# Another order for VectorE's program in a pipelined token tower

## The chip, the cores and the metric

One core of a Trainium2 chip runs the kernel. The metric is the device time of one execution in microseconds, the median of several.

## The reference

For each of 32 clips of 40000 samples: frames of 100 samples with a hop of 160 (250 tokens), a windowed Fourier transform as a matmul, mel energies, logarithm, and an embedding to C = 192 features (h0). Then four blocks, each added to its input and each behind a layernorm over the 192 features:

```python
h = tok(x)                                  # 32 x 250 x 192
h = h + attention_64_queries(layernorm(h))  # 64 queries on the other 186 tokens, transposed, projected
h = h + top2_of_8_experts(layernorm(h))     # router, softmax, two experts weighed per token
h = h + attention_250(layernorm(h))         # normalised over the clip; queries, keys, values
h = h + top1_of_8_ffn(layernorm(h))         # switch, one-hot mask, gelu, second layer, times probability
```

The experts of the second block are all computed for all tokens and combined with weights that are zero for all but two; the hidden layer of the last block is computed for all eight and masked by the one-hot row.

## The kernel before

Every engine runs a program of its own, a function `step(j, par, clip)` called for j = 0 to 37 by `run` (L284). Stage S of the work does clip j - STAGES[S] in step j (L83): A, L (frames to h0) with distance 0, B (first attention) 1, C (router) and X (expert combination) 2, N (statistics over the clip) 3, D (second attention) 4, E (switch and hidden layer) 5, O (output) 6. So a step works on seven clips at once, and steps 6 to 31 have all stages. Steps 8 to 31 are a hardware loop over pairs of steps, the others are written out. A clip's 250 tokens lie as two halves (t) of T = 125 partitions; PSUM has one bank a stage, and two for the experts (bank_x[0], bank_x[1]).

All order is written by hand: within an engine the order of the `step` function's lines, between engines and between dependent operations of one engine a semaphore and `wait_ge`. DVE's own waits go to one counter, `ve_own` (L275), or to ve_weigh, ve_pair and others. `settled(dve)` (L304) puts a no-operation behind a wait.

PE's step (L794 on) in its order: transposes of frames, y2, y0, y1; the output matmuls of O (L843 to L849); the transform (L854), scores of B (L861), mel (L871); queries and keys of D; **the router of C** (L752, into bank_c); transposes of y3; experts 0 and 1 into bank_x; mix of B (L906); scores of D (L917); **the switch matmuls of E** (L752, bank_e), which wait for ve_y3s; the embedding (L937, L939); **experts 2**; values; **transposes of hot** (L955); experts 3; the hidden layer's first half (L759); the projection of B (L985); transposes of probs_d (L993); experts 4, 5; the hidden layer's second half; mix of D (L1014 to L1016); experts 6, 7. `experts(x_, xp, g)` writes expert pair g // 2 for half g % 2 into bank_x[g % 2], and from g = 2 on waits for ve_combined to reach 8 x + g - 1:

```python
                if g >= 2 or old(x_, 1):
                    pe.wait_ge(ve_combined, 8 * x_ + g - 1)
```

so experts 2 waits for the first of DVE's two operations at L1081 of `combine(x_, xp, 0)`. `combine` (L1067) does four operations: for t = 0, 1 the pair's first expert times its weight plus the sum so far (L1076, ve_pair), and then for t = 0, 1 the second expert (L1081, ve_combined).

DVE's step in its order: `low_parts` of D and of C (the low halves of the split 16-bit operands, L1043 on all 128 partitions and L1044 from partitions 64 to 127); normalize y3 (L1063); route_scaled (L1121), route_prob (L1124) and out_sb (L1133) of O; log_s of A (L1140, written to partitions 64 to 103); of C top (L1147), neg_top (L1149), top_at (L1152), pick_hot (L1157); qk_tl of D (L1164); of C denom (L1169), denom1 (L1173), rdenom (L1176), pick_w (L1178), pick_mix (L1183), mix_w (L1187); `low_parts` of E; combine 0; neg_max of D (L1205); of E best, neg_best, best_at and hot (L1213 to L1226); of B rsum_b (L1233), mix_b (L1237, and L1240 from partitions 64 to 127); `statistics` 0 (bn_stats L1050, bn_aggr L1057); values_l; combine 1; clip_var_eps, clip_rvar; h1 (L1269) and statistics 1; probs_tl (L1277); combine 2; normalize y1; rsum_d, h3 (L1295) and statistics 3; combine 3; statistics 2.

ACT does, around these places and in this order: qk_th (L595), top_exp (L601, waits for neg_top), the copies y_s and y_g of E (L606, L607; the second gives ac_y3g), y2 (L616), h0 (L625), probs_d (L634), values_h (L640). POOL, which the change leaves as it is, waits for out_sb, copies h2 to h3 (L446) and adds y0 to h0 (L454), makes the layernorms' reciprocal deviations from the moments (L414, L418), and units_l (L485, L489).

## Time and profile before

| | us |
|---|---|
| median of 3 runs (834.24 to 835.88) | 835.58 |
| the profiled execution | 837.11 |
| its span, first to last instruction | 835.3 |
| PE busy in the span | 769.1 |
| DVE busy in the span | 705.1 |
| ACT, POOL busy in the span | 551.9, 315.8 |
| mean granted clock of TensorE, share of full speed | 0.982 |

An execution is the span and 1.8 us around it. The profiled one is 1.5 us above the median. The rows of the trace name an instruction by its start in the span, its duration, engine, line, operation and operands (out<-in, with buffer numbers left out); several of a kind in a row stand together as x2, with the time from the first one's start to the last one's end. What stands in square brackets is the engine's idle time before it and what ended it. PE's operations overlap, so the next one starts well before the end of the last. DVE's overlap too, by less.

### The profile page before, as it was taken

How to read it: one execution, taken by the hardware profiler on the slowest of the kernel's cores; microseconds unless marked ns; L12 is line 12 of the kernel's file. 1: busy time of each engine (PE TensorE's matmuls, PEld its weight loads, DVE VectorE, ACT ScalarE, POOL GpSimd, SP SyncE). 2: the span in 40 equal slices, each digit the busy share in tenths (PEclk: the TensorE clock that was granted, in tenths of full speed). 3: DMA queues.
4: the chain of work that ended last, by engine and by line, in shares of the span. 5: the costliest groups of instructions: out<-in, count | busy, mean ns of one | idle time of the engine just before them, and what ended most of it. 6: DMA issues, size and time to landing. Idle time of an engine off the chain costs nothing.

```text
span 835.3 us, 20818 instructions
## 1 busy us (share of the span) xinstructions
PE 769.1 (92%) x6420; PEld 681.7 (82%) x6420; DVE 705.1 (84%) x2711; ACT 551.9 (66%) x1316; POOL 315.8 (38%) x663
## 2 busy tenths in 40 slices
PE   5397999999999999999999999999999999999865
PEld 3275888888998888888898888888889888888754
DVE  1278899999999999999999999999999999998641
ACT  4346376766777776676676777676677777656653
POOL 2114344334443444334444434433444444433321
PEclk9999899999999999999999999999999999999995
DMA  3200000000000000000000000000000000000000
GB/s 98 71 6 11 1 1 16 15 17 15 15 7 7 14 14 14 14 14 14 14 12 3 13 14 14 14 14 14 14 14 4 10 14 14 9 10 11 11 14 15
DMA packets 19306, 12.86 MB, mean 15 GB/s; under 512 B 9224, under 2 KB 18816, under 8 KB 19274
## 3 DMA queue, kind: packets, MB, share of 16 engines
q1 hardware_dynamic: 19274, 12.47, 5.7%
q8 instruction: 16, 0.26, 0.1%
q14 instruction: 16, 0.13, 0.1%
HBM read 6.32 MB, written 6.14 MB: 15 GB/s over the span
## 4 chain that ended last, share of the span: by engine, by line
PE 46%; DVE 36%; issue 10%; DMA 3%; ACT 3%; DVEq 1%; POOL 1%; SPq 1%; ACTq 0%; POOLq 0%
PE bank_x L752 13%; PE bank_c L759 8%; DVE h L1076 4%; DVE h L1081 3%; DMA expert_f<-in_expert_w 3%; DVE y_s L1044 2%; DVE stats L1050 2%; DVE y L1063 2%; PE bank_b L985 2%; DVE neg_max L1205 2%; PE bank_d L759 2%; DVE qk_tl L1164 2%; PE bank_e L955 2%; DVE h L1295 2%; PE bank_d L993 2%
## 5 line engine op out<-in xcount | busy, mean ns | idle before, releaser
L752 PE MATMUL bank_x<-expert_h,y_s 128*125 128x384 f16 x1024 | 214.3, 332 | 4.2 <-DVE h L1081 4.2
L414 POOL TENSOR_SCALAR var_eps<-moments 125x2 f32<-125x2 f32 x128 | 30.3, 237 | 370.4 <-DVE moments L1057 254.2
L752 PEld LDWEIGHTS bank_x<-expert_h,y_s 128*125 128x125 f16 x1024 | 133.8, 138 | 31.1 <-DVE h L1081 10.1
L1076 DVE SCALAR_TENSOR_TENSOR h<-bank_x,mix_w,h 125x192 f32<-125x192 f32 x256 | 94.2, 408 | 3.0 <-PE bank_x L752 1.4
L418 POOL TENSOR_TENSOR rdev<-var_eps,minus_half 125x2 f32<-125x2 f32 x128 | 91.1, 712 | 10.7
L1081 DVE SCALAR_TENSOR_TENSOR h<-bank_x,mix_w,h 125x192 f32<-125x192 f32 x256 | 93.8, 408 | 0.0
L1050 DVE BATCH_NORM_STATS2 stats<-h 125x6 f32<-125x192 f32 x256 | 79.4, 352 | 6.5 <-ACT h L625 2.1
L752 PE MATMUL bank_x<-expert_h,y_g 97*125 97x384 f16 x256 | 84.9, 332 | 0.0
L759 PE MATMUL bank_c<-y_s,w_h 128*128 128x250 f16 x512 | 74.0, 273 | 4.8 <-ACT units_h L660 3.4
L759 PEld LDWEIGHTS bank_c<-y_s,w_h 128*128 128x128 f16 x512 | 50.3, 103 | 13.5 <-ACT units_h L660 4.3
L625 ACT ACTIVATE h<-bank_a 125x384 f32<-125x384 f32 x32 | 15.7, 490 | 63.4 <-PE bank_a L939 63.4
L1063 DVE TENSOR_SCALAR y<-h,moments,rdev 125x192 f32<-125x192 f32 x128 | 49.9, 430 | 4.1 <-POOL rdev L418 3.1
L843 PE MATMUL bank_e<-w_h,units_h 128*125 128x192 f16 x256 | 48.8, 250 | 1.2 <-ACT units_h L678 1.2
L844 PE MATMUL bank_e<-w_l,units_h 128*125 128x192 f16 x256 | 48.5, 249 | 0.0
L1057 DVE BATCH_NORM_AGGREGATE moments<-stats 125x2 f32<-125x6 f32 x256 | 31.7, 165 | 16.7
L485 POOL TENSOR_TENSOR units_l<-units,units_h 128x500 f16<-128x500 f32 x32 | 36.4, 1136 | 22.4 <-ACT units_h L660 22.4
L678 ACT ACTIVATE units<-bank_c 128x500 f32<-128x500 f32 x32 | 18.8, 587 | 37.5 <-PE bank_c L759 37.5
L489 POOL TENSOR_TENSOR units_l<-units,units_h 128x500 f16<-128x500 f32 x32 | 38.8, 1211 | 11.5 <-ACT units_h L678 11.5
L683 ACT ACT_TABLE_LOAD x33 | 42.3, 1283 | 0.6
L759 PE MATMUL bank_d<-xn_s,qk_h 128*128 128x250 f16 x320 | 39.9, 271 | 2.8 <-DVE xn_s L1044 2.8
L634 ACT ACTIVATE probs_d<-bank_d,neg_max 125x250 f32<-125x250 f32 x64 | 29.4, 464 | 19.2 <-DVE neg_max L1205 19.2
L652 ACT ACT_TABLE_LOAD x32 | 41.1, 1283 | 0.6
(220 smaller groups left out, 2280.9 us busy)
## 6 DMA issues: line engine op xcount, KB each, us to landing
out<-out_sb SPq DMA_DIRECT2D x32, 187.5 KB
frame_sb<-in_x SPq DMA_DIRECT2D x32, 97.7 KB
expert_f<-in_expert_w SPq DMA_DIRECT2D x1, 768.0 KB
expert_f<-in_expert_w SPq DMA_DIRECT2D x1, 582.0 KB
w_sb<-in_w SPq DMA_DIRECT2D x1, 384.0 KB
w_f<-in_w SPq DMA_DIRECT2D x1, 256.0 KB
w_f<-in_w SPq DMA_DIRECT2D x1, 210.0 KB
wv_f<-in_wv SPq DMA_DIRECT2D x1, 192.0 KB, 28.2
```

The lines of the kernel that those rows point to most:

```text
L418: pool.tensor_tensor(rdev[k][:, :], var_eps[k][:, :], minus_half[0:T, :], ALU.pow).then_inc(po_rdev[k], 1)
L489: pool.tensor_tensor(units_l[:, 2:4, :], units[:, 2:4, :], units_h[:, 2:4, :], ALU.subtract).then_inc(po_units, 1)
L652: act.preload_act_table(ACT.Gelu)
L683: act.preload_act_table_set("natural_log_exp_and_others")
L752: last = pe.matmul(out_ap, a_, w_, start=(n == 0), stop=(n == len(five) - 1))
L759: last = pe.matmul(out_ap, w_, a_, start=(n == 0), stop=(n == len(five) - 1))
L843: pe.matmul(out_ap, units_h[:, u, half(t)], w2_h[:, u, :], start=(u == 0), stop=False)
L844: pe.matmul(out_ap, units_h[:, u, half(t)], w2_l[:, u, :], start=False, stop=False)
L1050: dve.bn_stats(stats[k][:, t, :], src[:, t, :]).then_inc(ve_own, 1)
L1063: last = dve.tensor_scalar(dst[:, t, 0:C], src[:, t, :], moments[k][:, t, 0:1], rdev[k][:, t:t + 1], ALU.subtract, ALU.mult)
L1076: dve.scalar_tensor_tensor(h2[xp][:, t, :], bank_x[t][0:T, 0:C], mix_w[xp][:, t, 2 * pair:2 * pair + 1], so_far[:, t, :], ALU.mult, ALU.ad ...
L1081: dve.scalar_tensor_tensor(h2[xp][:, t, :], bank_x[t][0:T, C:2 * C], mix_w[xp][:, t, 2 * pair + 1:2 * pair + 2], h2[xp][:, t, :], ALU.mult ...
```

## The change

VectorE's program is written in another order; the operations and their results stay the same. `low_parts` is split into low_head and low_tail, `statistics` into bn and aggregate, `combine` into combine_first and combine_second, and other operations stand between the parts. The counter ve_own gives way to one semaphore for each of these results (their declarations are left out below). A new order follows for route_scaled and route_prob, top, neg_top and pick_hot, qk_tl, low_parts of E, the reciprocal and mix_b of B, neg_max, statistics 0, 1 and 3, h1 against clip_rvar, and rsum_d. The other engines' programs are untouched.

```diff
     last.then_inc(s_split, 1)
-def low_parts(bank, parts):
+def low_head(bank, parts):
     dve.tensor_tensor(parts[:, 2, :], bank[:, 0:TOKENS], parts[:, 0, :], ALU.subtract)
+def low_tail(bank, parts):
     return dve.tensor_tensor(parts[0:KB, 1, :], bank[KB:128, TOKENS:2 * TOKENS],
                              parts[KB:128, 1, :], ALU.subtract)
-def statistics(k, src, b, own):
-    for t in range(2):
-        dve.bn_stats(stats[k][:, t, :], src[:, t, :]).then_inc(ve_own, 1)
-    dve.wait_ge(ve_own, own + 2)
+def bn(k, src, t):
+    dve.bn_stats(stats[k][:, t, :], src[:, t, :]).then_inc(ve_bn[k], 1)
+def aggregate(k, b):
+    dve.wait_ge(ve_bn[k], 2 * b + 2)
     if old(b, 1):
...
     return last
-def combine(x_, xp, pair):
+def combine_first(x_, xp, pair):
     so_far = h2[xp] if pair else h1[xp]
...
                                  ALU.mult, ALU.add).then_inc(ve_pair, 1)
+def combine_second(x_, xp, pair):
+    done = 8 * x_ + 2 * pair
     for t in range(2):
...
     lp, bp, cp, xp, dp, ep, op = ((par + STAGES[s]) % 2 for s in "LBCXDEO")
-    own = own_before(j)
     if first(j, 0):
...
         dve.wait_ge(s_load["attention"], LOADED["attention"])
+    if o is not None:
+        dve.wait_ge(ac_route_exp, 2 * o + 2)
+        dve.tensor_scalar(route_scaled[:, :], route_sum[:, :], OUT_SCALE, None,
+                          ALU.mult).then_inc(ve_scaled, 1)
     if d is not None:
         dve.wait_ge(ac_xnt, d + 1)
-        low_parts(bank_d, xn_s).then_inc(ve_xnt, 1)
+        low_head(bank_d, xn_s)
+    if o is not None:
+        dve.wait_ge(ve_scaled, o + 1)
+        dve.reciprocal(route_prob[:, :], route_scaled[:, :]).then_inc(ve_prob, 1)
+    if d is not None:
+        low_tail(bank_d, xn_s).then_inc(ve_xnt, 1)
     if c is not None:
         dve.wait_ge(ac_y1g, c + 1)
-        low_parts(bank_c, y1_s[cp]).then_inc(ve_y1s, 1)
+        low_head(bank_c, y1_s[cp])
+        low_tail(bank_c, y1_s[cp]).then_inc(ve_y1s, 1)
     if e is not None:
...
     if o is not None:
-        dve.wait_ge(ac_route_exp, 2 * o + 2)
-        dve.tensor_scalar(route_scaled[:, :], route_sum[:, :], OUT_SCALE, None,
-                          ALU.mult).then_inc(ve_own, 1)
-        dve.wait_ge(ve_own, own + 1)
-        dve.reciprocal(route_prob[:, :], route_scaled[:, :]).then_inc(ve_own, 1)
-        own = own + 2
-        dve.wait_ge(ve_own, own)
+        dve.wait_ge(ve_prob, o + 1)
         dve.wait_ge(pe_out, o + 1)
...
         last.then_inc(ve_out, 1)
+    if c is not None:
+        dve.wait_ge(pe_router, c + 1)
+        settled(dve)
+        for t in range(2):
+            dve.max(top[:, t, :], bank_c[0:T, t * EXPERTS:(t + 1) * EXPERTS]).then_inc(ve_top_found, 1)
     if a is not None:
...
     if c is not None:
-        dve.wait_ge(pe_router, c + 1)
-        settled(dve)
-        for t in range(2):
-            dve.max(top[:, t, :], bank_c[0:T, t * EXPERTS:(t + 1) * EXPERTS]).then_inc(ve_own, 1)
-        dve.wait_ge(ve_own, own + 2)
+        dve.wait_ge(ve_top_found, 2 * c + 2)
         dve.tensor_scalar(neg_top[:, :], top[:, :, 0], -1.0 / EXPERT_SCALE, None,
...
             dve.max_index(top_at[:, t, :], top[:, t, :],
-                          bank_c[0:T, t * EXPERTS:(t + 1) * EXPERTS]).then_inc(ve_own, 1)
-        own = own + 4
-        dve.wait_ge(ve_own, own)
+                          bank_c[0:T, t * EXPERTS:(t + 1) * EXPERTS]).then_inc(ve_top_index, 1)
+    if d is not None:
+        dve.wait_ge(ac_qk, d + 1)
+        dve.scalar_tensor_tensor(qk_tl[:, :, :], halves(bank_d, 128, TOKENS), clip_rvar[:, :],
+                                 qk_th[:, :, :], ALU.mult, ALU.subtract).then_inc(ve_qk, 1)
+    if c is not None:
+        dve.wait_ge(ve_top_index, 2 * c + 2)
         dve.tensor_tensor(pick_hot[:, :, :, :],
...
                           ALU.is_equal).then_inc(ve_pick, 1)
-    if d is not None:
-        dve.wait_ge(ac_qk, d + 1)
-        dve.scalar_tensor_tensor(qk_tl[:, :, :], halves(bank_d, 128, TOKENS), clip_rvar[:, :],
-                                 qk_th[:, :, :], ALU.mult, ALU.subtract).then_inc(ve_qk, 1)
-    if c is not None:
         dve.wait_ge(ac_top_exp, 2 * c + 2)
...
                                  ALU.mult, ALU.add).then_inc(ve_weigh, 1)
+    if e is not None:
+        dve.wait_ge(ac_y3g, e + 1)
+        low_head(bank_e, y3_s)
+    if c is not None:
         dve.wait_ge(ve_weigh, 5 * c + 1)
...
                           ALU.mult).then_inc(ve_weigh, 1)
+    if e is not None:
+        low_tail(bank_e, y3_s).then_inc(ve_y3s, 1)
+    if c is not None:
         dve.wait_ge(ve_weigh, 5 * c + 2)
         dve.reciprocal(rdenom[:, :], denom1[:, :]).then_inc(ve_weigh, 1)
+    if b is not None:
+        dve.wait_ge(pe_mix_b, b + 1)
+        dve.reciprocal(rsum_b[:, :], bank_b[:, C:C + 1]).then_inc(ve_rsum_b, 1)
+    if c is not None:
         dve.wait_ge(ve_weigh, 5 * c + 3)
...
                           ALU.mult).then_inc(ve_weigh, 1)
+    if b is not None:
+        dve.wait_ge(ve_rsum_b, b + 1)
+        dve.tensor_scalar(mix_b[0:QUERIES, :, 0:QUERIES],
+                          bank_b[0:QUERIES, 0:C].rearrange("q (r i) -> q i r", i=3)[:, 0:3:2, :],
+                          rsum_b[0:QUERIES, :], None, ALU.mult)
+    if c is not None:
         dve.wait_ge(ve_weigh, 5 * c + 4)
...
                           ALU.mult).then_inc(ve_weigh, 1)
+    if b is not None:
+        dve.tensor_scalar(mix_b[QUERIES:128, 0, 0:QUERIES], bank_b[QUERIES:128, 1:C:3],
+                          rsum_b[QUERIES:128, :], None, ALU.mult).then_inc(ve_mix_b, 1)
+    if c is not None:
         dve.wait_ge(ve_weigh, 5 * c + 5)
...
                           ALU.add).then_inc(ve_mix_w, 1)
-    if e is not None:
-        dve.wait_ge(ac_y3g, e + 1)
-        low_parts(bank_e, y3_s).then_inc(ve_y3s, 1)
+    if d is not None:
+        dve.wait_ge(pe_scores_d, d + 1)
+        for t in range(2):
+            last = dve.tensor_reduce(neg_max[:, t:t + 1], bank_d[0:T, t * TOKENS:(t + 1) * TOKENS],
+                                     AX_X, ALU.max, negate=True)
+        last.then_inc(ve_max_d, 1)
     if x_ is not None:
...
         dve.wait_ge(ve_mix_w, x_ + 1)
-        combine(x_, xp, 0)
-    if d is not None:
-        dve.wait_ge(pe_scores_d, d + 1)
-        for t in range(2):
-            last = dve.tensor_reduce(neg_max[:, t:t + 1], bank_d[0:T, t * TOKENS:(t + 1) * TOKENS],
-                                     AX_X, ALU.max, negate=True)
-        last.then_inc(ve_max_d, 1)
+        combine_first(x_, xp, 0)
+        combine_second(x_, xp, 0)
+    if l is not None:
+        dve.wait_ge(ac_h0, l + 1)
+        bn(0, h0[lp], 0)
     if e is not None:
...
         for t in range(2):
-            dve.max(best[:, t, :], bank_e[0:T, t * EXPERTS:(t + 1) * EXPERTS]).then_inc(ve_own, 1)
-        dve.wait_ge(ve_own, own + 2)
+            dve.max(best[:, t, :], bank_e[0:T, t * EXPERTS:(t + 1) * EXPERTS]).then_inc(ve_best_found, 1)
+    if l is not None:
+        bn(0, h0[lp], 1)
+    if e is not None:
+        dve.wait_ge(ve_best_found, 2 * e + 2)
         dve.tensor_scalar(neg_best[:, :], best[:, :, 0], -1.0, None, ALU.mult).then_inc(ve_best, 1)
...
             dve.max_index(best_at[:, t, :], best[:, t, :],
-                          bank_e[0:T, t * EXPERTS:(t + 1) * EXPERTS]).then_inc(ve_own, 1)
-        own = own + 4
-        dve.wait_ge(ve_own, own)
+                          bank_e[0:T, t * EXPERTS:(t + 1) * EXPERTS]).then_inc(ve_best_index, 1)
+    if l is not None:
+        aggregate(0, l)
+    if e is not None:
+        dve.wait_ge(ve_best_index, 2 * e + 2)
         dve.tensor_tensor(hot[:, :, 0:64].rearrange("p t (i n) -> p t i n", i=2)[:, :, :, 0:EXPERTS],
...
                           ALU.not_equal).then_inc(ve_hot, 1)
-    if b is not None:
-        dve.wait_ge(pe_mix_b, b + 1)
-        dve.reciprocal(rsum_b[:, :], bank_b[:, C:C + 1]).then_inc(ve_own, 1)
-        own = own + 1
-        dve.wait_ge(ve_own, own)
-        dve.tensor_scalar(mix_b[0:QUERIES, :, 0:QUERIES],
-                          bank_b[0:QUERIES, 0:C].rearrange("q (r i) -> q i r", i=3)[:, 0:3:2, :],
-                          rsum_b[0:QUERIES, :], None, ALU.mult)
-        dve.tensor_scalar(mix_b[QUERIES:128, 0, 0:QUERIES], bank_b[QUERIES:128, 1:C:3],
-                          rsum_b[QUERIES:128, :], None, ALU.mult).then_inc(ve_mix_b, 1)
-    if l is not None:
-        dve.wait_ge(ac_h0, l + 1)
-        statistics(0, h0[lp], l, own)
-        own = own + 2
     if d is not None:
...
     if x_ is not None:
-        combine(x_, xp, 1)
+        combine_first(x_, xp, 1)
+        combine_second(x_, xp, 1)
     if n is not None:
...
         dve.tensor_scalar(clip_var_eps[:, :], bank_a[:, 0:1], EPS, None, ALU.add).then_inc(ve_clip_var, 1)
+    if b is not None:
+        dve.wait_ge(pe_proj_b, b + 1)
+        dve.wait_ge(po_h1, b + 1)
+        dve.tensor_tensor(h1[bp][0:QUERIES, 0, :], bank_b[0:QUERIES, 0:C], h0[bp][0:QUERIES, 0, :],
+                          ALU.add).then_inc(ve_h1, 1)
+    if n is not None:
         dve.wait_ge(ve_clip_var, n + 1)
...
     if b is not None:
-        dve.wait_ge(pe_proj_b, b + 1)
-        dve.wait_ge(po_h1, b + 1)
-        dve.tensor_tensor(h1[bp][0:QUERIES, 0, :], bank_b[0:QUERIES, 0:C], h0[bp][0:QUERIES, 0, :],
-                          ALU.add).then_inc(ve_h1, 1)
         dve.wait_ge(ve_h1, b + 1)
-        statistics(1, h1[bp], b, own)
-        own = own + 2
+        for t in range(2):
+            bn(1, h1[bp], t)
     if d is not None:
...
                           ALU.subtract).then_inc(ve_probs_t, 1)
+    if b is not None:
+        aggregate(1, b)
     if x_ is not None:
-        combine(x_, xp, 2)
+        combine_first(x_, xp, 2)
+        combine_second(x_, xp, 2)
+    if d is not None:
+        dve.wait_ge(ac_probs_d, 2 * d + 2)
+        dve.reciprocal(rsum_d[:, :], sum_d[:, :]).then_inc(ve_rsum_d, 1)
     if b is not None:
...
     if d is not None:
-        dve.wait_ge(ac_probs_d, 2 * d + 2)
-        dve.reciprocal(rsum_d[:, :], sum_d[:, :]).then_inc(ve_own, 1)
-        own = own + 1
-        dve.wait_ge(ve_own, own)
+        dve.wait_ge(ve_rsum_d, d + 1)
         dve.wait_ge(pe_mix_d, d + 1)
...
         last.then_inc(ve_h3, 1)
+    if x_ is not None:
+        combine_first(x_, xp, 3)
+    if d is not None:
         dve.wait_ge(ve_h3, d + 1)
-        statistics(3, h3[dp], d, own)
-        own = own + 2
+        for t in range(2):
+            bn(3, h3[dp], t)
     if x_ is not None:
-        combine(x_, xp, 3)
+        combine_second(x_, xp, 3)
+    if d is not None:
+        aggregate(3, d)
+    if x_ is not None:
         dve.wait_ge(ve_combined, 8 * x_ + 8)
-        statistics(2, h2[xp], x_, own)
-        own = own + 2
+        for t in range(2):
+            bn(2, h2[xp], t)
+        aggregate(2, x_)
     if isinstance(j, int) and j in SPLITS:
...
                                  ALU.mult, ALU.subtract).then_inc(s_split, 1)
-OWN = {"L": 2, "B": 1 + 2, "C": 4, "X": 2, "D": 1 + 2, "E": 4, "O": 2}
```

## Rows read from the trace of the kernel before

**Rows 1.** The page, section on busy time and its share of the span
```profile
PE 769.1 (92%) x6420; PEld 681.7 (82%) x6420; DVE 705.1 (84%) x2711; ACT 551.9 (66%) x1316; POOL 315.8 (38%) x663
```

**Rows 2.** Who waited for whom, 124 to 735 us: us in total, times, longest
```profile
PEld bank_e L752 <- DVE y_s L1044: 14.3, 26, 0.8
...
PEld bank_x L752 <- DVE h L1081: 4.3, 26, 0.2
```

**Rows 3.** Timeline of PE, 433.5 to 442.6 us: start, duration, operation
```profile
434.78 0.20 PE L752 MATMUL bank_c<-router_h,y_g 97*125 97x8 f16 x1
...
438.56 0.27 PE L917 MATMUL bank_d<-xn_s,qk_tl 128*125 128x250 f16 x1
439.20 0.40 PE L752 MATMUL bank_e<-switch_h,y_s 128*125 128x8 f16 x4 [0.38 <-DVE y_s L1044]
...
440.30 0.86 PE L752 MATMUL bank_x<-expert_h,y_s 128*125 128x384 f16 x4
...
442.23 0.46 PE L955 MATMUL bank_e<-ident_sb,hot 125*105 125x125 f32 x2
```

**Rows 4.** Timeline of DVE, 434.2 to 443 us
```profile
434.42 0.41 DVE L1140 TENSOR_TENSOR log_s<-log_mel,log_s 40x250 f16<-40x250 f32 x1
435.08 0.25 DVE L1147 MAX8 top<-bank_c 125x8 f32<-125x8 f32 x2 [0.26 <-PE bank_c L752]
435.37 0.75 DVE L1149 TENSOR_SCALAR neg_top<-top 125x2 f32<-125x2 f32 x1
...
436.44 0.19 DVE L1157 TENSOR_TENSOR pick_hot<-iota_sb,top_at 125x32 f32<-125x32 f32 x1
436.55 0.73 DVE L1164 SCALAR_TENSOR_TENSOR qk_tl<-bank_d,clip_rvar,qk_th 128x500 f16<-128x500 f32 x1
437.20 0.15 DVE L1169 SCALAR_TENSOR_TENSOR denom<-exp_sum,top_exp 125x2 f32<-125x2 f32 x1
...
437.59 0.17 DVE L1176 RECIPROCAL rdenom<-denom 125x2 f32<-125x2 f32 x1
437.79 0.16 DVE L1178 TENSOR_TENSOR pick_w<-top_exp,rdenom 125x4 f32<-125x4 f32 x1
...
438.30 0.41 DVE L1043 TENSOR_TENSOR y_s<-bank_e,y_s 128x250 f16<-128x250 f32 x1
438.72 0.42 DVE L1044 TENSOR_TENSOR y_s<-bank_e,y_s 64x250 f16<-64x250 f32 x1
439.18 0.74 DVE L1076 SCALAR_TENSOR_TENSOR h<-bank_x,mix_w,h 125x192 f32<-125x192 f32 x2
439.83 0.73 DVE L1081 SCALAR_TENSOR_TENSOR h<-bank_x,mix_w,h 125x192 f32<-125x192 f32 x2
440.49 0.73 DVE L1205 TENSOR_REDUCE neg_max<-bank_d 125x1 f32<-125x250 f32 x2
...
442.28 0.34 DVE L1237 TENSOR_SCALAR mix_b<-bank_b,rsum_b 64x128 f32<-64x128 f32 x1
442.64 0.29 DVE L1240 TENSOR_SCALAR mix_b<-bank_b,rsum_b 64x64 f32<-64x64 f32 x1
```

**Rows 5.** Timeline of ACT, 434.4 to 438.2 us
```profile
437.31 0.38 ACT L607 ACTIVATE y_g<-bank_e 64x250 f16<-64x250 f32 x1
```

**Rows 6.** Timeline of POOL, 433 to 437 us
```profile
435.16 0.93 POOL L454 TENSOR_TENSOR h<-h,y 125x384 f32<-125x384 f32 x1
```

**Rows 7.** Timeline of PE at 760.3 and at 789.3 us
```profile
760.30 0.56 PE L768 MATMUL bank_e<-ident_sb,y 125*128 125x125 f32 x2 [0.96 <-DVE out_sb L1133]
...
789.27 0.60 PE L759 MATMUL bank_c<-y_s,w_h 128*128 128x250 f16 x4 [1.09 <-ACT units_h L660]
```

**Rows 8.** Busy time by stretch: us, each engine's us (instructions), PEclk, DMA share, GB/s
```profile
760.40:763.80 3.40, 3.40 (x13) 2.68 (x14) 3.18 (x15) 2.40 (x8) 0.38 (x1) 0.50 0.20 59
...
785.00:812.00 27.00, 19.70 (x182) 16.19 (x180) 13.21 (x49) 17.74 (x38) 7.74 (x11) 1.00 0.03 8
```

**Rows 9.** The same view over the full steps
```profile
124.10:731.30 607.20, 597.20 (x5203) 539.67 (x5201) 564.03 (x2185) 433.20 (x1041) 252.70 (x520) 1.00 0.05 13
```

More of the change, by code:

```diff
@@ L274, in tower @@
         ve_moments = [sem(f"ve_moments{k}") for k in range(4)]
-        ve_own = sem("ve_own")
+        ve_bn = [sem(f"ve_bn{k}") for k in range(4)]
+        ve_scaled, ve_prob, ve_rsum_b, ve_rsum_d = (
+            sem(n) for n in ("ve_scaled", "ve_prob", "ve_rsum_b", "ve_rsum_d"))
+        ve_top_found, ve_top_index, ve_best_found, ve_best_index = (
+            sem(n) for n in ("ve_top_found", "ve_top_index", "ve_best_found", "ve_best_index"))
         po_shift = {k: sem(f"po_shift{k}") for k in (0, 2)}
@@ L1166, in step @@
                 if c is not None:
+                    dve.wait_ge(ve_top_index, 2 * c + 2)
+                    dve.tensor_tensor(pick_hot[:, :, :, :],
+                                      iota_sb[0:T, :].unsqueeze(1).unsqueeze(1).to_broadcast([T, 2, 2, EXPERTS]),
+                                      top_at[:, :, 0:2].unsqueeze(3).to_broadcast([T, 2, 2, EXPERTS]),
+                                      ALU.is_equal).then_inc(ve_pick, 1)
                     dve.wait_ge(ac_top_exp, 2 * c + 2)
@@ L1317, in step @@
                                              ALU.mult, ALU.subtract).then_inc(s_split, 1)
-            OWN = {"L": 2, "B": 1 + 2, "C": 4, "X": 2, "D": 1 + 2, "E": 4, "O": 2}
-            def own_before(j):
-                return before(OWN, j)
             run(dve, step)
```

4 lines of the change are left out of this document (removed).

## The prediction, made before the changed kernel was run

> **What bounds the kernel now.** I read the page first: PE is busy 92% of the span and DVE 84% [rows 1]. Neither figure names the bound, so I went to the view of who waits for whom over the full steps, those in which all stages are at work. PE never waits for the sum of DVE's work there, only at three places, each once a step: for y_s (L1044) and for the combination h (L1081) [rows 2], and for hot, made by L1226 [rows 3]. In PE's timeline of one step the reader sees where they lie: 0.38 us idle before the switch matmuls (439.20), a start of bank_x at 440.30, just after DVE's first L1081 (439.83 + 0.41 = 440.24), and the transposes of hot at 442.23, just after L1226 [rows 3, 4]. PE runs the rest without a hole, about 1.1 us of 23.35 are idle. The full steps, 26 of them, fill 124.1 to 731.3 us, 607.2 us or 23.35 each [rows 9].
>
> So the kernel is bound by a loop that goes through both engines: PE's router matmuls end (434.78 + 0.20 = 434.98; call this R), DVE runs its program from top (435.08) to the first L1081, PE may then start bank_x (R + 5.32), and the rest of PE's program leads to the next R [rows 3, 4]. What counts is not how much DVE does in a step but **how much stands between top and the first L1081**.
>
> **The change, part by part.** It removes no arithmetic. (1) Operations that waited for the one just before them now have another in between. In DVE's timeline an independent operation starts 0.08 us before the end of its predecessor (L1081 at 439.83, then L1205 at 440.49, a pair of 0.73 in 0.65), and one that waits for its predecessor starts 0.03 us after its end (L1176 at 437.59, 0.17 long, then L1178 at 437.79) [rows 4]. A wait on one's own predecessor thus costs 0.11 to 0.12 us, and some 20 go in a step, over 2 us of DVE's time. That time is worth only what lies in the loop.
>
> The Trainium skill, page "VectorE: DVE Perf Modes", section "The DRAIN you can't avoid", says that the next operation does not start before the pipe is empty and that the semaphore costs nothing. The rows above show the overlap, so they speak against it here; it is a rival below.
>
> (2) What moves into the stretch between top and L1081: log_s (L1140, before top now), the reciprocal of b and both mix_b operations (L1237, L1240), and the pair neg_max (L1205); all stand behind the first combination or before top now. Low_head and low_tail of e come a little earlier in it. A walk through the new order from R, durations from [rows 4]: top at R+0.10; two MAX8, 0.25; log_s starts 0.03 behind them at R+0.38 and takes 0.41; neg_top starts at R+0.82, takes 0.17 when nothing holds it, ends R+0.99. It takes 0.75 in the row, since POOL's addition ran until 436.09 [rows 6] and neg_top ended 0.03 behind it; with out_sb ending earlier against R this hold is gone or small (0 to 0.2). The four index reads 0.28, qk_tl 0.65, pick_hot 0.11, denom 0.08: DVE is ready for low_head(e) at R+2.02. But that needs y_g from ACT, which ended at 437.69, 1.57 us after neg_top's end at 436.12 [rows 4, 5]: R+2.56, start R+2.59. The half us of waiting takes back most of what the removed waits gave. Then low_head 0.33, denom1 0.18, low_tail 0.45 (0.42, and 0.03 before the next), rdenom 0.17, 0.03 and pick_w at R+3.75, with the reciprocal of b beside it; first mix_b at R+3.83 (0.34 less 0.08), pick_mix 0.20 (32 elements, as pick_hot), second mix_b 0.32, mix_w 0.09 (as short as rdenom, less the overlap): neg_max at R+4.70 and 0.65 for the pair; the pair L1076 0.65; the first L1081 starts R+6.00 and ends R+6.41. PE starts 0.06 later: R+6.47. Operations behind the ones that work on partitions 64 up (L1044, L1240) start 0.03 late in the rows instead of 0.08 early; no row shows whether the second one behind, of another memory, does so too. Between 0 and 0.2 us for two such places; I take 0.08, since both ends are as near, and get R+6.55.
>
> The Trainium skill's page "VectorE: DVE Perf Modes", section "Two Vector instructions with no wait between them", would hold both of them (each reads PSUM from another start quadrant than the last reader of PSUM did); by it PE starts at R+6.66.
>
> Against R+5.32 that is **1.23 us later**. The wait for y_s before the switch matmuls goes (low_tail(e) ends near R+3.5, PE is there at R+3.7), but PE only arrives earlier at bank_x: without its idle time it is ready at about R+4.6, and stands 1.9 us. Hot: from bank_x to its transposes 1.93 us now [rows 3]. The new order takes neg_max (0.65) and some own waits (0.12 each) out of DVE's part of that and puts two bn_stats and a pair of bn_aggr in, nearly the same amount; I take 0.13 given back, between nothing and the 0.2 or so that PE idles there. Net +1.1 us a step.
>
> (3) What else moves costs nothing, with its cover: at the end and the start of a step DVE has then more than a microsecond in hand. The last combination needs PE's last bank_x, so DVE starts its step only 0.2 to 0.5 us earlier against PE, low_tail of d and c and out_sb are done before PE asks, and DVE then idles about 1 us until R. That is where the removed waits end up. POOL is released by out_sb and by the moments, all a little earlier. y1 may be held longer by POOL's units_l, in a stretch where DVE must wait for mix_d anyway. SP's queue gets its store earlier. The extra semaphores cost nothing while the sequencer works beside an operation.
>
> (4) **The clock.** PE standing 1.9 us in every step is new. In the trace the granted clock fell to 0.50 (1.2 of 2.4 GHz) for 3.4 us after PE had been idle 0.96 us at 760.30, and rose again [rows 7, 8]. An idle of 1.09 us at 789.27 left it at 1.00 [rows 7, 8]. Between never and every step, I take four in ten: 3.4 us at half rate lose 1.65 us of work, 0.7 a step. Bounds 0 and 1.65.
>
> **Sum.** The profiled execution took 837.1 us, with a span of 835.3. 26 steps at +1.1 make 29; the four partly filled steps (without switch, log_s or mix_b) about 3 together, the tail, a chain of latencies, gives back under 1: 868.5. The clock adds 26 x 0.7 = 18: 886.5. The median of the runs shown is 1.5 below the profiled one: **885**.
>
> **The rivals.**
> A, the forecast (0.58): PE stands before bank_x and the clock falls in some steps, 885; its own range 872 to 905.
> B (0.29): the same stall, the clock holds, 867. For it: idles of 1 us that left the clock alone. Against: this one is twice as long.
> C (0.05), the other side: DVE is the bound and the removed waits pay. For it: DVE is busy almost all the time, its idle time in a step is mere tenths. PE would lose its 1.1 us of waits: 26 x 1.1 = 29, so 807. It decides where the first L1081 ends before R+4.6; my walk gives 6.4, so some 1.8 us of moved work would have to be overlooked.
> D (0.05): removing waits gives nothing back on DVE. Eight of them lie in the stretch, 0.9 us, of which the wait for y_g hides part; +0.5 to 0.9 on top of A, 905. Against: the overlaps in [rows 4]. By the Trainium skill's section on the DRAIN it would come out this way.
> E (0.03): the reorder reaches no wait that counts, because PE finds the first L1081 done in either order, 835. Against: PE's start 0.06 behind it in every step.
>
> **Numbers.** 0.2%, about 1.7 us, is what a measurement of this kernel can tell from no change. Faster 0.05 (C), same 0.03 (E), slower 0.92 (A, B, D). The range runs from below B to above A and D's lower half: 858 to 906; C and E and the far end of D are left out.
>
> **What would show it.** In the new profile: PE idle 1.7 to 2.1 us before bank_x in each step, released by DVE h (the second operation of a pair); no wait for y_s; steps of 24.4 to 26 us; DVE's top waiting about 1 us for PE's router matmuls; low_head(e) waiting 0.5 us for ACT's y_g; log_s, mix_b and neg_max between top and the combination; PEclk below 9 in many slices. Steps of 22.3 us would show C. A stall as forecast with a clock of 1.00 throughout shows B, and steps of more than 25.5 us at full clock D.

## The result and the profile after

The changed kernel took 921.93 us, median of 4 runs (919.15 to 924.73), against 835.48 (834.24 to 835.88) before, measured beside it. The ratio is 1.104, with an interval of 1.100 to 1.108: slower, by 86 us. The prediction had 885 and a range of 858 to 906, so the direction was right and the time too low.

The page of the changed kernel, busy time by engine:
```profile
PE 792.9 (86%) x6420; PEld 705.9 (77%) x6420; DVE 699.7 (76%) x2711; ACT 553.0 (60%) x1316; POOL 309.2 (34%) x663
```
Against [rows 1], DVE's busy time fell by 5 us and PE's grew by 24 with the same 6420 instructions. PE's operations became longer: the mean granted clock is 0.949, against 0.982 before.

Who waited for whom, PE in the full steps, 136 to 787 us (total, times, longest):
```profile
PE bank_x L756 <- DVE h L1094: 50.6, 25, 2.0
PE bank_e L756 <- DVE y_s L1051: 4.8, 18, 0.3
PE bank_e L772 <- DVE out_sb L1150: 0.9, 5, 0.2
```
The wait of [rows 2] before the switch matmuls (L1051 is L1044 of before) shrank. A wait of 2.0 us before bank_x, once a step, took its place. PE's timeline of one step, 371.4 to 396.0 us:
```profile
378.34 0.20 PE L756 MATMUL bank_c<-router_h,y_g 97*125 97x8 f16 x1
...
382.22 0.39 PE L756 MATMUL bank_e<-switch_h,y_s 128*125 128x8 f16 x4
...
385.36 0.86 PE L756 MATMUL bank_x<-expert_h,y_s 128*125 128x384 f16 x4 [2.02 <-DVE h L1094]
...
387.06 0.43 PE L959 MATMUL bank_e<-ident_sb,hot 125*105 125x125 f32 x2
```
R is 378.54, so bank_x starts at R+6.82 where [rows 3] have R+5.32, and the hot transposes 1.70 later, not 1.93. DVE between them:
```profile
378.65 0.32 DVE L1159 MAX8 top<-bank_c 125x8 f32<-125x8 f32 x2 [1.14 <-PE bank_c L756]
379.00 0.41 DVE L1163 TENSOR_TENSOR log_s<-log_mel,log_s 40x250 f16<-40x250 f32 x1
379.45 0.17 DVE L1168 TENSOR_SCALAR neg_top<-top 125x2 f32<-125x2 f32 x1
...
381.22 0.42 DVE L1047 TENSOR_TENSOR y_s<-bank_e,y_s 128x250 f16<-128x250 f32 x1 [0.51 <-ACT y_g L611]
...
382.19 0.17 DVE L1202 RECIPROCAL rdenom<-denom 125x2 f32<-125x2 f32 x1
382.39 0.17 DVE L1206 RECIPROCAL rsum_b<-bank_b 128x1 f32<-128x1 f32 x1
382.48 0.14 DVE L1209 TENSOR_TENSOR pick_w<-top_exp,rdenom 125x4 f32<-125x4 f32 x1
...
383.39 0.17 DVE L1229 TENSOR_TENSOR mix_w<-pick_mix 125x16 f32<-125x16 f32 x1
383.60 0.74 DVE L1235 TENSOR_REDUCE neg_max<-bank_d 125x1 f32<-125x250 f32 x2
384.25 0.73 DVE L1085 SCALAR_TENSOR_TENSOR h<-bank_x,mix_w,h 125x192 f32<-125x192 f32 x2
384.90 0.73 DVE L1094 SCALAR_TENSOR_TENSOR h<-bank_x,mix_w,h 125x192 f32<-125x192 f32 x2
```
This is the forecast's walk, with its wait for y_g. pick_w, which had started 0.03 us behind rdenom, has rsum_b in between and starts 0.08 before its end. Two operations that wait for nothing of DVE's, rsum_b and neg_max, still start 0.03 us behind the end of their predecessor (382.36 and 383.56), not 0.08 ahead of it.

Most steps are worse. DVE and, in the second fence, POOL in the step that follows (R = 403.14):
```profile
402.43 0.74 DVE L1150 SCALAR_TENSOR_TENSOR out_sb<-bank_e,route_prob,h 125x192 f32<-125x192 f32 x2
403.25 0.25 DVE L1159 MAX8 top<-bank_c 125x8 f32<-125x8 f32 x2
403.52 0.55 DVE L1163 TENSOR_TENSOR log_s<-log_mel,log_s 40x250 f16<-40x250 f32 x1
404.11 0.79 DVE L1168 TENSOR_SCALAR neg_top<-top 125x2 f32<-125x2 f32 x1
```
```profile
403.30 0.51 POOL L450 COPY h<-h 125x384 f32<-125x384 f32 x1 [1.44 <-DVE out_sb L1150]
403.77 1.10 POOL L458 TENSOR_TENSOR h<-h,y 125x384 f32<-125x384 f32 x1
```
POOL's copy waits for out_sb, which here ends just behind R. So the copy and the addition run beside log_s and neg_top; neg_top takes 0.79 and ends 0.03 behind the addition (404.87). The step's bank_x starts at R+7.51. Five of the 25 full steps are like this one. In 15 others out_sb ends 0.2 to 0.6 us ahead of R, and log_s alone is long, 0.69 to 1.20 us; in the last five nothing is held. The Trainium skill, page "SBUF — State Buffer", section "Who interferes with whom", says that VectorE and GpSimd share one pair of ports under an exclusive lock: a VectorE operation with two SBUF inputs contends for it with a GpSimd operation that reads SBUF, and one in a 2-port mode shuts GpSimd out or is shut out for the whole instruction. log_s has two SBUF inputs, and neg_top's end just behind the addition agrees too; no row shows in which mode it runs.

Why is out_sb so late? The end of the step before, DVE and then POOL, and behind them the same operations before the change:
```profile
393.74 2.23 DVE L1072 TENSOR_SCALAR y<-h,moments,rdev 125x192 f32<-125x192 f32 x2
395.89 0.73 DVE L1334 SCALAR_TENSOR_TENSOR h<-bank_d,rsum_d,h 125x192 f32<-125x192 f32 x2
396.55 0.73 DVE L1085 SCALAR_TENSOR_TENSOR h<-bank_x,mix_w,h 125x192 f32<-125x192 f32 x2
```
```profile
393.60 1.14 POOL L489 TENSOR_TENSOR units_l<-units,units_h 128x500 f16<-128x500 f32 x1
394.72 1.14 POOL L493 TENSOR_TENSOR units_l<-units,units_h 128x500 f16<-128x500 f32 x1
```
```profile
448.61 1.14 POOL L485 TENSOR_TENSOR units_l<-units,units_h 128x500 f16<-128x500 f32 x1
449.25 0.90 DVE L1063 TENSOR_SCALAR y<-h,moments,rdev 125x192 f32<-125x192 f32 x2
449.92 1.23 POOL L489 TENSOR_TENSOR units_l<-units,units_h 128x500 f16<-128x500 f32 x1 [0.18 <-ACT units_h L678]
```
In both kernels POOL goes from rdev straight on to units_l. The change put aggregate(1) behind probs_tl, so rdev comes later against the rest. DVE's normalization of y1 now starts 0.14 us behind POOL's first units_l, not 0.64, and the second units_l follows the first without a gap. The pair takes 2.23 us and ends 0.11 behind the second units_l, where it took 0.90. The second half is held like this in 13 of the 25 full steps, the first in all.

Last, the clock. Stretches of the changed kernel: the full steps, the two steps above, and 3 us behind the stall of the second (columns as in [rows 8]):
```profile
136.20:787.20 651.00, 594.49 (x5002) 539.43 (x5000) 540.17 (x2103) 417.39 (x1000) 237.28 (x500) 0.96 0.05 11
371.40:396.00 24.60, 22.58 (x202) 20.72 (x200) 20.55 (x82) 16.64 (x41) 9.36 (x20) 1.00 0.05 13
396.00:422.90 26.90, 24.50 (x202) 22.07 (x200) 22.29 (x85) 16.63 (x41) 9.53 (x20) 0.94 0.05 11
...
411.00:414.00 3.00, 3.00 (x16) 2.62 (x15) 1.25 (x13) 0.00 (x0) 1.36 (x4) 0.50 0.00 0
```
The second step's bank_x in PE's timeline, against the 0.86 us that these four matmuls take at 385.36:
```profile
410.65 1.49 PE L756 MATMUL bank_x<-expert_h,y_s 128*125 128x384 f16 x4 [2.02 <-DVE h L1094]
```
After the same idle of 2.02 us the granted clock stayed at 1.00 in the first step and fell to 0.50 (1.2 GHz) for 3.4 us in the second. It did so in 16 of 25 full steps, each time 0.1 to 1.4 us after bank_x had started. From bank_x to the step's end is 10.64 us without a fall and 12.25 with one.

**Where 82 us of span went** (917.3 against 835.3): 25 full steps at 26.04 instead of 23.35 make 67; the steps before 124.1, which now end at 136.2, make 12; the rest, which holds the 26th full step, 3. The 2.69 of a full step are 1.52 us of longer walk (R+6.83, as measured in e8 below with nearly no holds, against 5.31), 0.40 of POOL's holds (R+7.23 on the mean) and 16/25 x 1.61 = 1.03 of clock, less 0.27 given back.

### The profile page after: what moved, and what is told of

Read it like the earlier page. It is cut to its first block, busy times and chain, and to the rows that moved or that the text cites. A ratio compares the mean times of both kernels' runs of the same rounds, so it can differ in the third digit from the quotient of the medians.

```text
span 917.3 us, 20554 instructions
## 1 busy us (share of the span) xinstructions
PE 792.9 (86%) x6420; PEld 705.9 (77%) x6420; DVE 699.7 (76%) x2711; ACT 553.0 (60%) x1316; POOL 309.2 (34%) x663
## 4 chain that ended last, share of the span: by engine, by line
PE 53%; DVE 23%; ACT 10%; issue 9%; DMA 3%; DVEq 1%; POOL 1%; SPq 0%; ACTq 0%; POOLq 0%
PE bank_x L756 17%; PE bank_c L763 6%; PE bank_d L756 4%; DVE h L1085 4%; DMA expert_f<-in_expert_w 3%; PE bank_d L763 3%; DVE h L1094 2%; DVE log_s L1163 2%; PE bank_b L865 2%; DVE y L1072 2%; PE bank_b L989 2%; PE bank_e L847 2%; PE bank_e L852 2%; PE bank_e L848 2%; PE bank_c L756 2%
## 5 line engine op out<-in xcount | busy, mean ns | idle before, releaser
L756 PE MATMUL bank_x<-expert_h,y_s 128*125 128x384 f16 x1024 | 226.1, 345 | 65.8 <-DVE h L1094 65.8
L756 PEld LDWEIGHTS bank_x<-expert_h,y_s 128*125 128x125 f16 x1024 | 140.3, 144 | 95.8 <-DVE h L1094 72.5
L1072 DVE TENSOR_SCALAR y<-h,moments,rdev 125x192 f32<-125x192 f32 x128 | 77.9, 649 | 3.3 <-POOL rdev L422 2.2
L644 ACT ACTIVATE values_h<-bank_d,clip_rdev_v 125x384 f16<-125x384 f32 x32 | 18.6, 581 | 71.7 <-PE bank_d L756 71.7
L1280 DVE SCALAR_TENSOR_TENSOR values_l<-bank_d,clip_rdev_v,values_h 125x384 f16<-125x384 f32 x32 | 19.8, 617 | 44.3 <-ACT values_h L644 44.3
L471 POOL TENSOR_TENSOR clip_rdev<-clip_var_eps,minus_half 128x1 f32<-128x1 f32 x32 | 18.3, 573 | 83.9 <-DVE clip_var_eps L1291 83.9
L605 ACT ACTIVATE top_exp<-top,neg_top 125x8 f32<-125x8 f32 x64 | 18.7, 293 | 42.5 <-DVE neg_top L1168 42.5
L489 POOL TENSOR_TENSOR units_l<-units,units_h 128x500 f16<-128x500 f32 x32 | 36.4, 1137 | 21.6 <-ACT units_h L664 21.6
L756 PE MATMUL bank_d<-wv_h,xn_s 128*125 128x192 f16 x320 | 43.4, 300 | 0.0
L756 PEld LDWEIGHTS bank_x<-expert_h,y_g 97*125 97x125 f16 x256 | 36.9, 144 | 8.3
```

Source lines behind the costliest of these rows:

```text
L489: pool.tensor_tensor(units_l[:, 0:2, :], units[:, 0:2, :], units_h[:, 0:2, :], ALU.subtract).then_inc(po_units, 1)
L756: last = pe.matmul(out_ap, a_, w_, start=(n == 0), stop=(n == len(five) - 1))
L1072: last = dve.tensor_scalar(dst[:, t, 0:C], src[:, t, :], moments[k][:, t, 0:1], rdev[k][:, t:t + 1], ALU.subtract, ALU.mult)
L1280: dve.scalar_tensor_tensor(values_l[:, :, :], halves(bank_d2, T, C), clip_rdev_v[0:T, :], values_h[:, :, :], ALU.mult, ALU.subtract).then_ ...
```

## The experiments

The table gathers the runs; full steps are the 25 that start with the seventh, clean ones those at full clock, means in us. "R to bank_x" is what the expectations call router end to second experts, "to hot" the stretch from there to the transposes of hot. "Low" counts the steps in which the clock fell. Kernels of one batch ran beside the kernel before (836.0, 836.3, 836.2). e1, e2, e4, e5, e6, e8 and e9 have one run each and no interval; the four runs of the changed kernel lie within 5.6 us.

| kernel | time | full step | R to bank_x | to hot | clean step | low |
|---|---|---|---|---|---|---|
| before | 835.5 | 23.35 | 5.31 | 1.93 | 23.35 | 0 |
| after | 921.9 | 26.04 | 7.23 | 2.21 | 24.76 | 16 |
| e1 | 901.5 | 25.52 | 6.62 | 2.44 | 25.00 | 12 |
| e2 | 890.9 | 25.23 | 6.81 | 2.05 | 24.56 | 10 |
| e3 | 859.6 | 24.03 | 5.60 | 2.31 | 24.03 | 0 |
| e4 | 904.9 | 25.53 | 6.98 | 1.93 | 24.64 | 12 |
| e5 | 896.7 | 25.21 | 7.43 | 1.69 | 25.21 | 0 |
| e6 | 853.8 | 23.84 | 5.98 | 1.81 | 23.69 | 2 |
| s1 | 836.0 | 23.36 | 5.32 | 1.93 | 23.36 | 0 |
| e8 | 898.2 | 25.25 | 6.83 | 1.92 | 24.58 | 10 |
| e9 | 878.9 | 24.64 | 6.86 | 1.69 | 24.64 | 0 |
| g1 | 827.0 | 23.06 | 5.01 | 1.93 | 23.06 | 0 |
| g2 | 818.8 | 22.74 | 4.70 | 1.93 | 22.74 | 0 |

**Is it the order at all?** s1 keeps the change's semaphores and helpers and puts every operation back into the old order.
One of the places, against the changed kernel:
```diff
-                if e is not None:
-                    dve.wait_ge(ac_y3g, e + 1)
-                    low_head(bank_e, y3_s)
                 if c is not None:
...
                     dve.tensor_tensor(mix_w[cp][:, :, :], pick_mix[:, :, 0, :], pick_mix[:, :, 1, :],
                                       ALU.add).then_inc(ve_mix_w, 1)
+                if e is not None:
+                    dve.wait_ge(ac_y3g, e + 1)
+                    low_head(bank_e, y3_s)
+                    low_tail(bank_e, y3_s).then_inc(ve_y3s, 1)
```


> The changed kernel's semaphores and split helpers with every operation of VectorE in the order of the kernel before. Theory (only the order costs): within 0.3 per cent of the kernel before, a step of 23.35 us, router end to second experts 5.31 us, TensorE at full clock in the full steps. Rival (the one counter for VectorE's own results, replaced by many, was worth something in itself, or the many increments cost): more than 1 per cent above the kernel before.

Measured 836.04, 0.9993 of before (0.9984 to 1.0002), a step of 23.36. The semaphores cost and bring nothing; only the order counts.

**The clock alone.** e5 leaves VectorE's order as changed and gives PE ten matmuls, whose results nobody reads, to do in the stall.
```diff
+FILLER = 10
...
+for k in range(FILLER if e is not None else 0):
+    pe.matmul(bank_d2[0:T, 0:PAIR], y1_s[xp][:, 0, 0:T], expert_h[:, 0, 0:PAIR],
+              start=True, stop=True)
 experts(x_, xp, 2)
```


> The changed kernel with ten matrix products of 384 columns whose results nobody reads put before TensorE's wait for the second experts, so that the engine works through most of the stall. Theory (the low clock comes from the idle stretch before the second experts): the granted clock is 1.00 in the full steps, the stretch from the second experts to the next step is 10.6 us in every one of them in place of 12.25 in two of three, and the whole is about 20 to 30 us below 920, so 890 to 900 us; the path from router end to second experts stays at 6.8 to 7.5 us. Rival (the clock falls for another cause, such as the amount of work in a step): the low stretches stay, and the time is at 920 us or above.

Measured 896.72, 25 us less, with 250 matmuls more. PE before bank_x, and the stretch of the full steps, in its trace:
```profile
374.38 0.86 PE L757 MATMUL bank_x<-expert_h,y_s 128*125 128x384 f16 x4 [0.40 <-DVE h L1098]
```
```profile
132.95:763.23 630.28, 611.20 (x5252) 549.60 (x5251) 551.81 (x2101) 415.91 (x1001) 237.28 (x500) 1.00 0.05 12
```
The idle is 0.40 us, the clock 1.00, and bank_x to the next step takes 10.64 in every full step. So the idle before bank_x causes the fall. R to bank_x is 7.43 here, not shorter but longer than 7.23: without falls a hold by POOL meets every full step, while in the changed kernel five have none, and each of these follows a step in which the clock fell. The Trainium skill, page "TensorE: Matmul & The Clock Gate", Part 1, has the clock set by how busy the engine has recently been; the run agrees, since nothing but PE's work changed.

**POOL's holds alone.** e8 exchanges two operations of POOL, so that its addition runs while POOL waited for out_sb.
```diff
-        pool.tensor_copy(h3[dp][:, :, :], h2[dp][:, :, :]).then_inc(po_h3, 1)
...
         pool.tensor_tensor(h1[bp][:, :, :], h0[bp][:, :, :], y0[bp][:, :, 0:C],
                            ALU.add).then_inc(po_h1, 1)
+        pool.tensor_copy(h3[dp][:, :, :], h2[dp][:, :, :]).then_inc(po_h3, 1)
```


> The changed kernel with two operations of GpSimd's step exchanged: the addition that makes the second half's sum stands ahead of the copy that waits for the output's last operation, so it runs while GpSimd waited, and only the copy (about 0.5 us) is left behind the output. Theory (the logarithm and the negated top value take 550 to 1200 and 790 ns in place of 413 and 169 because they wait for GpSimd's copy and addition on two SBUF tensors): both are at 413 and 169 ns in every full step, router end to second experts 6.82 us in all of them in place of 7.23 on the mean; the clock still falls in some steps; the whole 903 to 914 us. Rival (they are long for another cause, such as their own operands): no change of their durations, 919 us or above.

Measured 898.23, below the 903 expected. POOL and DVE of a step in which the copy still meets log_s (R = 391.99):
```profile
390.99 1.04 POOL L450 TENSOR_TENSOR h<-h,y 125x384 f32<-125x384 f32 x1 [0.28 <-issue]
392.16 0.50 POOL L459 COPY h<-h 125x384 f32<-125x384 f32 x1
```
```profile
392.38 0.55 DVE L1154 TENSOR_TENSOR log_s<-log_mel,log_s 40x250 f16<-40x250 f32 x1
392.96 0.17 DVE L1158 TENSOR_SCALAR neg_top<-top 125x2 f32<-125x2 f32 x1
```
neg_top is at 0.17 in every full step, log_s at 0.41 except in 6, where it takes 0.55; R to bank_x is 6.83. So the hold is the cause of 0.40 us a step; in those 6 steps the copy still lengthens log_s, where the theory had 0.41 in every one. Fewer steps fell in clock, 10 in place of 16; that part was not foreseen, and it is why the time is below the range.

**Both together.** e9 is e8 with e5's matmuls.

> The changed kernel with both: GpSimd's addition ahead of its copy, and the ten unread matrix products before the second experts. Theory (the loss of a full step is the longer walk of VectorE, the holds by GpSimd, and the low clock, and these add up): clock 1.00 in the full steps, every full step at 7.13 + 6.82 + 10.64 = 24.6 us, so 25 times 0.6 us below the kernel with the products alone (896.7 us): 880 to 886 us. What is left above the kernel before, about 1.25 us in a full step and the start, is the moved operations alone. Rival (with the hold gone something else takes its place): steps of 25.0 us or more, 893 us or above.

Measured 878.94, 1 below the range. Its full steps:
```profile
129.91:745.85 615.94, 606.18 (x5251) 550.65 (x5250) 537.42 (x2101) 415.89 (x1001) 236.65 (x500) 1.00 0.05 12
```
A step is 24.64. The three causes nearly add up, in span: the moved operations 877.1 - 835.3 = 42, the clock 896.4 (e8) - 877.1 = 19, the holds 894.9 (e5) - 877.1 = 18, together 79 of 82. Taken away first instead of last, from 917.3, the clock counts 22 and the holds 21, together 85: the two depend on each other a little, as e5 and e8 showed.

**What the moved operations do.** e1 puts neg_max back behind combine 0, e2 puts rsum_b and mix_b back behind hot, e6 moves neg_max alone in the kernel before. The diff of e6:
```diff
+if d is not None:
+    dve.wait_ge(pe_scores_d, d + 1)
+    for t in range(2):
+        last = dve.tensor_reduce(neg_max[:, t:t + 1],
+                                 bank_d[0:T, t * TOKENS:(t + 1) * TOKENS],
+                                 AX_X, ALU.max, negate=True)
+    last.then_inc(ve_max_d, 1)
 if x_ is not None:
...
     combine(x_, xp, 0)
-if d is not None:
-    dve.wait_ge(pe_scores_d, d + 1)
...
-    last.then_inc(ve_max_d, 1)
```
e1 and e2 against the changed kernel (the reverse move of the same lines in e1; in e2):
```diff
-dve.reciprocal(rsum_b[:, :], bank_b[:, C:C + 1]).then_inc(ve_rsum_b, 1)
...
-dve.tensor_scalar(mix_b[QUERIES:128, 0, 0:QUERIES], bank_b[QUERIES:128, 1:C:3],
-                  rsum_b[QUERIES:128, :], None, ALU.mult).then_inc(ve_mix_b, 1)
...
 dve.tensor_tensor(hot[:, :, MASK:KM],
...
+dve.reciprocal(rsum_b[:, :], bank_b[:, C:C + 1]).then_inc(ve_rsum_b, 1)
...
+dve.tensor_scalar(mix_b[QUERIES:128, 0, 0:QUERIES], bank_b[QUERIES:128, 1:C:3],
+                  rsum_b[QUERIES:128, :], None, ALU.mult).then_inc(ve_mix_b, 1)
```


> The kernel before with one part of the change done alone: the two negated maxima of the scores stand ahead of the first combination. Theory (an operation that moves ahead of the first combination lengthens the stretch from the router's end to the second experts by its own price, and shortens the stretch from there to the hot choice by about as much, so that the clean step hardly changes and the loss comes from the low clock): router end to second experts from 5.31 to about 5.95 us, second experts to hot choice from 1.93 to about 1.5 to 1.7 us, a clean step 23.5 to 23.8 us, TensorE's idle before the second experts from about 0.5 to 1.1 us; the whole 840 to 860 us, above 850 only if the low clock shows in some steps. The forecast's own arithmetic (0.65 us in each of 26 steps, nothing given back but 0.13) gives 849 us. Rival (the place of this operation costs nothing): 835 us.

> The changed kernel with one thing put back: the two negated maxima of the scores stand behind the first combination again, where the kernel before has them. Theory (the path from the router's end to the second experts is lengthened by the very operations that stand in it, and the clock falls because of the stall this makes): the two reductions and their wait leave the path, so router end to second experts goes from 6.82 to about 6.1 to 6.3 us where nothing holds it, TensorE's idle before the second experts from 2.02 to about 1.4 us, a full step from about 26.0 to about 25.0 us, the whole about 885 to 898 us; fewer full steps show the low clock, though some still do. Rival (the interleaving as a whole, with its waits, is what costs, not the place of one operation): the stall stays above 1.9 us and the time at about 915 us.

> The changed kernel with the reciprocal and the two products of the mixing weights put back behind the hot choice; the maxima of the scores stay ahead of the first combination. Theory: with them back, neither the stretch from the router's end to the second experts nor the one to the hot choice contains them, so the former falls from 6.82 to about 6.0 to 6.2 us and the latter stays at 1.69; a clean step goes from 24.60 to about 23.8 to 24.0 us, fewer steps show the low clock, and the whole is 860 to 885 us. Putting the maxima back, which only exchanged one stretch for the other (clean step 24.80), left 901. Rival (the two parts count alike): the clean step stays at 24.6 us and the whole at 900 us.

e6: 853.79, as expected; R to bank_x +0.67, to hot -0.24 where the clock holds: 1.69 is PE's own work between the two, so nothing below it can be given back. Two steps fell in clock, after idles of 0.75. e1: 901.48, above the 885 to 898 expected. bank_x came 0.45 earlier where nothing held it, and hot 0.62 later, for in the new order the two bn_stats and neg_max all stand ahead of hot. A clean step is no shorter; what is less are the falls, 12, and the start, by 4 us. e2: 890.91, above the 860 to 885 expected, and R to bank_x 6.81, not 6.0 to 6.2. The expectation had started from a step without holds. log_s, or log_s and neg_top, took 0.3 to 0.8 us more in every full step, 0.59 on the mean against 0.44 in the changed kernel, since out_sb ended 0.28 us ahead of R on the mean and not 0.48, and so POOL's copy and addition fell on them. Without these holds R to bank_x is 6.22. So 0.57 us left the stretch, and 0.15 of it came back as longer holds.

e3 puts three things back at once: those two, and log_s ahead of top.
```diff
-if c is not None:
-    dve.wait_ge(pe_router, c + 1)
...
 if a is not None:
...
+if c is not None:
+    dve.wait_ge(pe_router, c + 1)
...
```

> The changed kernel with three things put back in the stretch from the router's end to the second experts: the maxima of the scores behind the first combination, the reciprocal and the two products of the mixing weights of the token's sample behind the hot choice, and the row maximum's logarithm ahead of the top values; every other interleaving of the change stays. Theory (only what stands in this stretch costs): router end to second experts about 4.9 to 5.3 us, the stall 0.1 to 0.5 us, the clock at or near 1.00 in full steps, a step 22.8 to 23.5 us, the whole 820 to 842 us. Rival 1 (the order of the rest, above all the aggregation behind the probabilities' transpose that makes the normalized half wait for GpSimd, costs as much by itself): the second experts are met in time, but the whole stays above 860 us. Rival 2 (the interleaving costs nothing and gains nothing anywhere): within 0.5 per cent of 835.

859.59, ratio 1.029 (1.027 to 1.032): above the theory's 820 to 842, and not rival 1 either, since the second experts were not met in time (R+5.60, TensorE idle 0.5 to 1.0 us). Waits of DVE and PE, 125 to 725 us:
```profile
PE bank_x L756 <- DVE h L1094: 19.7, 25, 1.0
DVE y_s L1047 <- ACT y_g L611: 12.8, 25, 0.5
PE bank_e L959 <- DVE hot L1237: 11.4, 25, 0.5
```
The rest of the interleaving costs too, and POOL's hold is there, on neg_top, 0.1 to 0.6 us in 22 of the 25 full steps: low_head(e) stands amid the chain of the weights and waits 0.5 us for ACT, and bn_stats between the links of hot make PE wait 0.5 us for it.

e4 puts aggregate(1) back ahead of probs_tl.
```diff
     for t in range(2):
         bn(1, h1[bp], t)
+    aggregate(1, b)
...
-if b is not None:
-    aggregate(1, b)
```

> The changed kernel with the second aggregation ahead of the transpose of the probabilities, so that the second normalized half can start before GpSimd scales the values. Theory (VectorE runs late at the end of a step because the second normalization is held while GpSimd works; so its copy and its addition fall on the logarithm and the negated top value): both halves of the normalization take below 500 ns each, the output's last operation ends ahead of the router's end, the logarithm takes about 410 ns and the negated top value about 170 ns in most steps, router end to second experts 6.8 us on the mean in place of 7.25, the whole 8 to 14 us less than 920. Rival (what makes them long is not that GpSimd's work falls on them): both keep their long durations in the same share of the steps, and the time stays within 3 us of 920.

904.93, 17 less. In its trace, with the first units_l at 384.33 and the second at 386.09:
```profile
385.04 0.82 DVE L1072 TENSOR_SCALAR y<-h,moments,rdev 125x192 f32<-125x192 f32 x2
```
The two operations of y1 took 0.54 and 0.37 us in every full step, so it is shown that the late aggregation made them long. The second half of the expectation held only in part: neg_top was at 0.17 in every full step, but log_s still took about 0.81 us in every other one, and R to bank_x is 6.98 on the mean. So y1's hold accounts for 0.25 us of the step's longer walk from R, and 0.19 of hold is left without it.

**A version from the theory.** g1 keeps the change's semaphores. Between top and the first combination stand only qk_tl, the chain of the weights and, once ACT has delivered, y_s; then neg_max and hot without anything between; behind them rsum_b, mix_b and the statistics; aggregate(1) is early. g2 adds e8's exchange on POOL. The order of g1, in short:
```
log_s, top, neg_top, top_at, qk_tl, pick_hot, denom, denom1, rdenom, pick_w, low_head(e),
pick_mix, low_tail(e), mix_w, combine 0, neg_max, best, neg_best, best_at, hot, rsum_b,
bn 0, mix_b, bn 0, values_l, aggregate 0, combine 1, ...
```


> A version built from the theory, with the separate semaphores of the change: behind the router's end only the chain that ends in the expert weights (logarithm ahead of the top values, then the chain, with the two residual operations of the third half put between the last links, when ScalarE has delivered), then the first combination, the maxima, the hot choice without statistics between its links, and only behind it the mixing weights with the statistics between them; the second aggregation ahead of the transpose of the probabilities. Theory: router end to second experts 4.9 to 5.1 us (5.31 before), second experts to hot choice 1.7 to 1.95 us, a step 22.7 to 23.1 us in place of 23.35, clock at 1.00, the whole 818 to 831 us, so faster than both kernels. Rival (separate semaphores and interleaving bring VectorE nothing, or GpSimd's holds eat what they bring): 835 us or above.

> The version built from the theory, with GpSimd's addition ahead of its copy. Theory: the negated top value is no longer held for 280 to 770 ns, router end to second experts falls from 5.01 us on the mean to 4.75 to 4.85 us in every full step, where TensorE's own work ahead of the second experts becomes the bound; a step 22.8 us in place of 23.06; the whole 817 to 823 us. Rival (the addition now falls on the second normalization and the output's operations, which run late in turn): 827 us or above.

g1: 826.96, ratio 0.990 (0.988 to 0.991). g2: 818.84, ratio 0.980 (0.978 to 0.982), 17 us less than before. Full steps of g2:
```profile
121.30:689.80 568.50, 566.67 (x5002) 518.73 (x5001) 514.44 (x2100) 416.67 (x1001) 238.18 (x500) 1.00 0.05 13
```
PE is busy 566.67 of 568.50 us: 22.74 a step is what PE's own work takes, and splitting of the same kind as lost 86 us helps where it shortens the chain. What the exchange on POOL alone would bring the kernel before was not run.

## Why the prediction missed

- **The bound** was named rightly: the stretch from top to the first second operation of the combination. Taking 0.61 us from it (g2) took 0.61 from the step, down to PE's own 22.74; adding 0.67 (e6) gave back only the 0.33 behind it.
- **(1) What a wait costs, and rival D.** Where the operation behind is not held, the removed wait gave its 0.11 us (pick_w above). The walk came within 0.3 us of the forecast's with holds nearly gone (e9), of which most has other causes (next point), and a step at full clock took 24.76, so D, with another 0.5 to 0.9 us and steps above 25.5, is out. The Trainium skill's section "The DRAIN you can't avoid" (page "VectorE: DVE Perf Modes") adds to the rule that the prediction took from it that a next operation that is not held starts earlier. The rows agree with that addition.
- **(2) The walk** was 6.55 and measured 6.75 to 6.83: the term is short by 0.2 to 0.3. About 0.12 of it are the two places for which the forecast took 0.08 of a possible 0.2: both were held, rsum_b and neg_max. By the Trainium skill's section "Two Vector instructions with no wait between them" (same page) both are held, and the 6.66 worked out with it was nearer. Another 0.09 is low_head(e), at R+2.68 instead of 2.59. Hot gave back 0.24, not 0.13. The net of moved work alone is 1.29 (e9) against 1.1.
- **(2) POOL's hold "gone or small (0 to 0.2)"** is the first step that failed: the hold costs 0.40 a step on the mean (e8), and it reached log_s, which the walk took at 0.41.
- **(3) "Costs nothing"** failed, and is the larger part of why (0.25 of the 0.40, e4). The forecast saw that units_l might hold y1 and called it covered because DVE must wait for mix_d there. It was not: the sum with mix_d followed the hold at once (395.89), everything to out_sb ran late, and DVE idled about 1 us until R in the first of the two steps shown (1.14), not at all in the second. With y1 freed (e4), out_sb still ends only 0.6 us ahead of R in every other step, as it did before the change, and POOL's operations still reach log_s, which now stands behind top.
- **(4) The clock.** The price of a fall, 1.65, was right (1.61). Its frequency was not: 16 in 25, not four in ten, so 1.03 a step against 0.7. The four in ten was a choice between two idles of about 1 us, one with a fall and one without. Rival B, the clock holds, is out.
- **The sum.** 26 steps at 1.8 gave 47; 25 at 2.69 gave 67. The 0.89 a step between them are the hold 0.40, the falls 0.33 and the moved work 0.19, to within 0.03. The start took 12, not about 3: the clock was low for 20.5 us of it (6.8 before), and its second to sixth steps took 1.3 to 3.8 us more each. How these 12 divide was not isolated; in e9 the start is still 6 longer than before.

Still open: what decides whether a stall of the same length lowers the clock. The runs give only counts (0 falls at 0.5 to 1.0 us of idle in e3, 2 at 0.75 in e6, 10 to 16 at 1.5 to 2.0), and g1 was not split into its parts.

## What to carry to other kernels

To fill the gaps of a dependent chain pays only off the loop that sets the period: find the first result that another engine waits for, count everything that stands ahead of it, and put in only what that engine needs anyway and what is ready. Then look at which GpSimd operations run beside VectorE's at the new time: here an operation that started 0.14 us behind GpSimd's and not 0.64 was held for a microsecond more. And price an idle of the matmul engine by its clock too: here another 1.6 us were lost behind the stall of 2.0 us in 16 steps of 25.
